# Cross-attention: ctx loaded twice instead of turned on TensorE

## The edit

The host lays out ctx a second time as `ctxN`, with 96 rows per batch: the 77 keys, the last 13 again, and 6 rows of zeros. It is loaded into a tile of its own behind x. The turns on TensorE, GpSimd's laying out of columns and the tile `ctx_ps` go. The high part of ctx is now three ScalarE copies from SBUF, made after the completion of the probabilities; the low part is a GpSimd subtraction in place of a VectorE one. The freed bank gives `pT_ps` two buffers. The order on VectorE changes too: two adds and the reciprocal now stand ahead of the two subtractions for the probabilities.

```diff
...
 
         x_sb = [sbuf(f"x_sb{s}", [P, T, C, P]) for s in range(UNROLL)]
         ctxT_sb = [sbuf(f"ctxT_sb{s}", [P, C, K]) for s in range(UNROLL)]
+        ctxN_sb = [sbuf(f"ctxN_sb{s}", [S, C * P]) for s in range(UNROLL)]
         identity = sbuf("identity", [P, P])
         neg_max = [sbuf(f"neg_max{s}", [P, T]) for s in range(2)]
         exps = [sbuf(f"exps{s}", [P, T, K]) for s in range(2)]
...
         inv_sum = [sbuf(f"inv_sum{s}", [P, T]) for s in range(2)]
 
         probs = [sbuf(f"probs{s}", [P, T, P]) for s in range(2)]
-        ctx_cols = [sbuf(f"ctx_cols{s}", [P, C, P]) for s in range(2)]
-
         pT = [[sbuf(f"pT{s}_{n}", [P, R], F32R) for n in range(2)] for s in range(2)]
         ctx = [[sbuf(f"ctx{s}_{n}", [P, C * P], F32R) for n in range(2)] for s in range(2)]
 
         scores = [psum(f"scores{s}", [P, 512]) for s in range(2)]
-        pT_ps = psum("pT_ps", [P, 512])
-        ctx_ps = psum("ctx_ps", [P, 512])
+        pT_ps = [psum(f"pT_ps{s}", [P, 512]) for s in range(2)]
         context = [psum(f"context{c}", [P, R]) for c in range(C)]
 
         x_loaded = [semaphore(f"x_loaded{s}") for s in range(UNROLL)]
         ctx_loaded = [semaphore(f"ctx_loaded{s}") for s in range(UNROLL)]
+        rows_loaded = [semaphore(f"rows_loaded{s}") for s in range(UNROLL)]
         first_loaded = [None] + [semaphore(f"first_loaded{t}") for t in range(1, T)]
         stored = [semaphore(f"stored{s}") for s in range(UNROLL)]
         identity_zeroed = semaphore("identity_zeroed")
...
         exps_ready = semaphore("exps_ready")
         inv_sum_ready = semaphore("inv_sum_ready")
         probs_ready = semaphore("probs_ready")
-        ctx_cols_ready = semaphore("ctx_cols_ready")
         probs_turned = semaphore("probs_turned")
-        ctx_turned = semaphore("ctx_turned")
 
         ctx_high_ready = semaphore("ctx_high_ready")
         ctx_low_ready = semaphore("ctx_low_ready")
...
                 sp.dma_start(ctxT_sb[b.slot][:], ctxT[b.index]).then_inc(ctx_loaded[b.slot], DMA)
                 if b.offset > 0:
                     sp.dma_start(x_sb[b.slot][:], xT[b.index]).then_inc(x_loaded[b.slot], DMA)
-                    return
-
-                for t in range(T):
-                    sp.dma_start(x_sb[0][:, t], xT[0, :, t]).then_inc(first_loaded[t] if t else x_loaded[0], DMA)
+                else:
+
+                    for t in range(T):
+                        sp.dma_start(x_sb[0][:, t], xT[0, :, t]).then_inc(first_loaded[t] if t else x_loaded[0], DMA)
+                sp.dma_start(ctxN_sb[b.slot][:], ctxN[b.index]).then_inc(rows_loaded[b.slot], DMA)
 
             def store_by_chunk(b):
 
...
             pool.wait_ge(identity_zeroed, 1)
             nc.gpsimd.affine_select(out=identity[:], in_=identity[:], compare_op=ALU.not_equal, fill=1.0,
                                     base=0, pattern=[[-1, P]], channel_multiplier=1).then_inc(identity_ready, 1)
-
-            def arrange_ctx(b):
-
-                cols, source = ctx_cols[b.parity], ctxT_sb[b.slot]
-                nc.gpsimd.tensor_copy(cols[:, :, 0:K], source[:])
-                nc.gpsimd.tensor_copy(cols[:, :, K:K + Z], source[:, :, 2 * Q:K])
-                nc.gpsimd.tensor_copy(cols[:, :, 3 * Q:P], source[:, :, 0:Q]).then_inc(ctx_cols_ready, 1)
 
             def wait_for_sums(b):
                 if b.offset >= 2:
...
                                                    scale.to_broadcast(list(source.shape)), ALU.mult)
                 last.then_inc(probs_ready, 1)
 
+            def low_ctx(b):
+
+                stack0, stack1 = ctx[b.parity]
+                pool.wait_ge(ctx_high_ready, b.index + 1)
+                nc.gpsimd.tensor_tensor(stack1[0:K, :], ctxN_sb[b.slot][0:K, :], stack0[0:K, :].bitcast(F32),
+                                        ALU.subtract).then_inc(ctx_low_ready, 1)
+
             def step(i, t):
-
-                b = Batch(i, t + 1)
-                pool.wait_ge(ctx_loaded[b.slot], b.round * DMA + DMA)
-                if t >= 1:
-                    pool.wait_ge(ctx_turned, b.index - 1)
                 wait_for_sums(Batch(i, t))
                 normalise(Batch(i, t))
-                arrange_ctx(b)
-
-            pool.wait_ge(ctx_loaded[0], DMA)
-            arrange_ctx(Batch(0, 0))
-            steps(pool, step, end=B - 1)
-            wait_for_sums(Batch(0, B - 1))
-            normalise(Batch(0, B - 1))
+                if t >= 1:
+                    low_ctx(Batch(i, t - 1))
+
+            steps(pool, step, end=B)
+            low_ctx(Batch(0, B - 1))
 
         @block.tensor
         def _(pe):
 
             pe.wait_ge(identity_ready, 1)
 
-            pe.wait_ge(pads_zeroed, 6)
+            pe.wait_ge(pads_zeroed, 4)
 
             def score(b):
                 pe.wait_ge(ctx_loaded[b.slot], b.round * DMA + DMA)
...
                                                 ctxT_sb[b.slot][:, c, :], start=(c == 0), stop=(c == C - 1))
                 last.then_inc(scores_ready, 1)
 
-            def turn_ctx(b):
-                pe.wait_ge(ctx_cols_ready, b.index + 1)
-                if b.offset >= 1:
-
-                    pe.wait_ge(ctx_low_ready, b.index)
-                for c in range(C):
-                    last = nc.tensor.transpose(ctx_ps[:, c * P:(c + 1) * P], ctx_cols[b.parity][:, c, :],
-                                               identity[:])
-                last.then_inc(ctx_turned, 1)
-
             def turn_probs(b):
                 pe.wait_ge(probs_ready, b.index + 1)
-                if b.offset >= 1:
-
-                    pe.wait_ge(probs_stacked, b.index)
+                if b.offset >= 2:
+
+                    pe.wait_ge(probs_stacked, b.index - 1)
                 for t in range(T):
-                    last = nc.tensor.transpose(pT_ps[:, t * P:(t + 1) * P], probs[b.parity][:, t, :],
+                    last = nc.tensor.transpose(pT_ps[b.parity][:, t * P:(t + 1) * P], probs[b.parity][:, t, :],
                                                identity[:])
                 last.then_inc(probs_turned, 1)
 
...
                     last.then_inc(context_ready, 1)
 
             def step(i, t):
-                if t >= 1:
-                    turn_ctx(Batch(i, t - 1))
                 score(Batch(i, t))
                 if t >= 1:
                     turn_probs(Batch(i, t - 1))
...
                     attend(Batch(i, t - 2))
 
             steps(pe, step, end=B)
-            turn_ctx(Batch(0, B - 1))
             attend(Batch(0, B - 2))
             turn_probs(Batch(0, B - 1))
             attend(Batch(0, B - 1))
...
 
             def high_ctx(b):
                 stack0, stack1 = ctx[b.parity]
-                act.wait_ge(ctx_turned, b.index + 1)
+                rows = ctxN_sb[b.slot]
+                act.wait_ge(rows_loaded[b.slot], b.round * DMA + DMA)
                 if b.offset >= 2:
 
                     act.wait_ge(context_ready, b.index * C - C)
-                copy(stack0[:], ctx_ps[:])
-                copy(stack1[3 * Q:P, :], ctx_ps[Q:2 * Q, :]).then_inc(ctx_high_ready, 1)
+                copy(stack0[0:S, :], rows[:])
+                copy(stack0[3 * Q:P, :], rows[0:Q, :])
+                copy(stack1[3 * Q:P, :], rows[Q:2 * Q, :]).then_inc(ctx_high_ready, 1)
 
             def high_probs(b):
                 act.wait_ge(probs_turned, b.index + 1)
-                copy(pT[b.parity][1][:], pT_ps[:]).then_inc(probs_high_ready, 1)
+                copy(pT[b.parity][1][:], pT_ps[b.parity][:]).then_inc(probs_high_ready, 1)
 
             def complete_probs(b):
 
                 act.wait_ge(probs_low_ready, b.index + 1)
-                copy(pT[b.parity][0][0:K, :], pT_ps[0:K, :]).then_inc(probs_stacked, 1)
+                copy(pT[b.parity][0][0:K, :], pT_ps[b.parity][0:K, :]).then_inc(probs_stacked, 1)
 
             def exponentiate(b):
 
...
                 last.then_inc(exps_ready, 1)
 
             def step(i, t):
-                if t >= 1:
-                    high_ctx(Batch(i, t - 1))
-                    high_probs(Batch(i, t - 1))
                 exponentiate(Batch(i, t))
                 if t >= 1:
+                    high_probs(Batch(i, t - 1))
                     complete_probs(Batch(i, t - 1))
+                    high_ctx(Batch(i, t - 1))
 
             steps(act, step, end=B)
             high_ctx(Batch(0, B - 1))
...
         def _(dve):
 
             for s in range(2):
-                for tile in (probs[s][:, :, K + Z:3 * Q], ctx_cols[s][:, :, K + Z:3 * Q], ctx[s][1][2 * Q:3 * Q, :].bitcast(F32)):
+                for tile in (probs[s][:, :, K + Z:3 * Q], ctx[s][1][2 * Q:3 * Q, :].bitcast(F32)):
                     nc.vector.memset(tile, 0.0).then_inc(pads_zeroed, 1)
 
             def add(b, c):
...
 
                 return nc.vector.tensor_tensor(out, value, high.bitcast(F32), ALU.subtract)
 
-            def low_ctx(b):
-                stack0, stack1 = ctx[b.parity]
-                if b.offset >= 2:
-
```

(42 more changed lines are left out.)

## What the kernel has to compute

```python
scores = jnp.einsum('brd,bfd->brf', x, ctx)
weights = jax.nn.softmax(scores, axis=-1)
context = jnp.einsum('brf,bfd->brd', weights, ctx)
return x + context
```

## Baseline

| what | before |
|---|---|
| time, median of 3 (lowest to highest) | 429.15 us (426.16 to 429.31) |
| span of the profiled execution | 423.2 us |
| TensorE matmul busy | 408.0 us (96%) |
| VectorE busy | 344.2 us (81%) |
| ScalarE busy | 224.9 us (53%) |
| GpSimd busy | 134.1 us (32%) |
| DMA | 144.45 MB, mean 341 GB/s, queue q1 93.0% of 16 engines' span |

### One profiled run, no edit

The page is one execution under the profiler, slowest core; times in us unless marked ns, Lnnn a source line. Parts: engine busy times, 40 slices in busy tenths (PEclk is TensorE's granted clock), DMA queues, the critical chain, the costliest instruction groups (busy, mean ns, idle before and its releaser), DMA issues.

```text
span 423.2 us, 9921 instructions
## 1 busy us (share of the span) xinstructions
PE 408.0 (96%) x3072; PEld 382.4 (90%) x3072; DVE 344.2 (81%) x582; ACT 224.9 (53%) x769; POOL 134.1 (32%) x390
## 2 busy tenths in 40 slices
PE   4999999999999999999999999999999999999991
PEld 4999999999999999999999999999999999999971
DVE  1178888888888888888888888888888898888885
ACT  1265645555555565555555556556455555555651
POOL 1132332333233233233223323323323332332330
PEclk9999999999999999999999999999999999999998
DMA  7997999999999999999999999999999999964438
GB/s 266 418 414 268 387 358 357 366 368 354 349 390 353 352 378 357 354 363 365 357 356 377 353 343 391 354 353 371 361 343 375 366 364 343 385 249 198 186 130 280
DMA packets 32027, 144.45 MB, mean 341 GB/s; under 512 B 3216, under 2 KB 15504, under 8 KB 16016
## 3 DMA queue, kind: packets, MB, share of 16 engines
q1 hardware_dynamic: 32016, 144.32, 93.0%
HBM read 77.20 MB, written 67.11 MB: 341 GB/s over the span
## 4 chain that ended last, share of the span: by engine, by line
PE 96%; DVE 1%; DMA 1%; issue 0%; ACT 0%; DVEq 0%; SPq 0%
PE scores L252 55%; PE context L285 27%; PE pT_ps L272 7%; PE ctx_ps L262 7%; DMA x_sb<-xT 1%; DVE x_sb L364 1%; DVE pT L369 1%; ACT pT L308 0%; DVEq L74 0%; SPq L149 0%; DVE inv_sum L403 0%
## 5 line engine op out<-in xcount | busy, mean ns | idle before, releaser
L252 PE MATMUL scores<-ctxT_sb,x_sb 128*128 128x77 f32 x2048 | 243.1, 278 | 5.8 <-DMA x_sb<-xT 5.8
L252 PEld LDWEIGHTS scores<-ctxT_sb,x_sb 128*128 128x128 f32 x2048 | 240.3, 196 | 5.8 <-issue 5.8
L364 DVE TENSOR_TENSOR x_sb<-context,x_sb 128x512 f32<-128x512 f32 x256 | 170.5, 688 | 29.2 <-PE context L285 25.1
L308 ACT ACTIVATE pT<-pT_ps 128x512 fp32r<-128x512 f32 (+1 forms) x128 | 76.3, 596 | 177.6 <-DVE pT L369 95.6
L215 POOL TENSOR_TENSOR probs<-exps,inv_sum 128x308 f32<-128x308 f32 (+2 forms) x192 | 82.9, 460 | 273.9 <-DVE inv_sum L403 273.9
L285 PE MATMUL context<-pT,ctx 128*128 128x512 f32 x512 | 133.5, 402 | 3.7 <-DVE x_sb L364 3.7
L285 PEld LDWEIGHTS context<-pT,ctx 128*128 128x128 f32 x512 | 91.2, 189 | 20.7 <-issue 4.1
L369 DVE TENSOR_TENSOR pT<-pT_ps,pT 64x512 fp32r<-64x512 f32 (+1 forms) x128 | 88.4, 691 | 5.6 <-ACT pT L308 1.6
L336 ACT ACTIVATE exps<-scores,neg_max 128x77 f32<-128x77 f32 x256 | 79.5, 331 | 11.4 <-DVE neg_max L395 11.4
L308 ACT ACTIVATE ctx<-ctx_ps 128x512 fp32r<-128x512 f32 (+1 forms) x128 | 75.0, 586 | 0.8
L369 DVE TENSOR_TENSOR ctx<-ctx_ps,ctx 77x512 fp32r<-77x512 f32 x64 | 43.9, 687 | 20.4 <-ACT ctx L308 20.4
(11 more groups left out here) (9 smaller groups left out, 2.2 us busy)
## 6 DMA issues: line engine op xcount, KB each, us to landing
x_sb<-xT SPq DMA_DIRECT2D x63, 1024.0 KB, 6.5
outT<-x_sb SPq DMA_DIRECT2D x62, 1024.0 KB, 4.7
ctxT_sb<-ctxT SPq DMA_DIRECT2D x64, 154.0 KB, 4.6
outT<-x_sb SPq DMA_DIRECT2D x8, 256.0 KB, 3.5
x_sb<-xT SPq DMA_DIRECT2D x4, 256.0 KB, 4.8
```

The costliest lines, as they stand in the source:

```text
L252: last = nc.tensor.matmul(tiles(scores[b.parity])[:, t, :], x_sb[b.slot][:, t, c, :], ctxT_sb[b.slot][:, c, :], start=(c == 0), stop=(c == ...
L308: return nc.scalar.activation(out, in_, ACT.Copy)
L364: nc.vector.tensor_tensor(x, context[c][:].rearrange("p (t r) -> p t r", t=T), x, ALU.add).then_inc(chunk_added, 1)
```

## A guess before measuring

It took a loop of waits from one attend to the next as the bound, 7.3 us a batch, 1.05 over 6.24; 62 batches add 65 us, 429 becoming about 493. It predicted 490 us, range 462 to 508.

## Measured

Slower: a run takes 20.8% more time than it did.

| | before | after |
|---|---|---|
| time, median | 429.23 us (426.16 to 429.45) | 515.39 us (514.89 to 517.24) |
| ratio to before | | 1.2075, 95% interval 1.2015 to 1.2135 |
| span of the profiled execution | 423.2 us | 513.1 us |
| TensorE matmul busy | 408.0 us, 96% | 417.8 us, 81% |
| DMA | 144.45 MB, 341 GB/s | 157.04 MB, 306 GB/s |

The changed kernel is 86 us slower by these two medians. The profiled execution of the kernel before was a quicker one than they suggest: every execution that is on record with both figures took about 1.8 us more than its span, so the span of 423.2 us belongs to a time of about 425.0 us.

What follows compares the result with a forecast made beforehand.

Steps and rivals of the forecast that it cites:

- this loop: From one attend through VectorE, ScalarE and GpSimd to the next: 7.3 us a batch, 1.05 over 6.24, TensorE idling over 1 us.
- One turn of the loop: Sum from attend to attend: 0.75, 1.35, 0.2, 1.4, 0.6, 1.75, about 1.0 and handovers about 0.25, together 7.3 us.
- 1.75 us for the three ScalarE copies: ScalarE's copies for the high part of ctx, at 0.59 us each.
- 1.0 us for GpSimd's subtraction: GpSimd's subtraction of 512 elements for ctx, about 1.0 us, from three multiplies over 488 elements taking 1.30 us.
- the adds with the reciprocal: On VectorE after the attend's start: two adds 1.35 us and the reciprocal 0.2 us.
- The price of the second load: DMA: 197 KB more per batch at 365 GB/s is 0.54 us, period near 6.8 us, hidden under the loop, perhaps stretching it.
- The way in which it might have ended on the other side: High part and GpSimd's subtraction overlap, DMA exceeds 365 GB/s: 5.8 us period, about 401 us; faster 0.06, within 1% 0.04.

## Looking back

### Why the prediction was wrong in its size and right in its mechanism

**The main cause.** The kernel became 86 us slower, 515.39 for 429.23 us (90 us against the 425.19 us of 13 more executions of the kernel before), because the change closed a loop between batches: an attend waits for GpSimd's low part of ctx, that for ScalarE's copies, those for the completing copy, that for two subtractions on VectorE, those for two adds, and those for the attend before. One turn of it takes 7.47 us, where TensorE's work had set 6.24. With the ctx copies and GpSimd's subtraction moved to the front of their engines' steps, and nothing left out, the kernel took 429.32 us. With the two adds alone taken out of the loop, by putting them behind the two subtractions on VectorE, it took 461.26 us.

**The prediction named this loop** and priced it at 7.3 us a batch. It added that to 493 us and forecast 490 us in a range of 462 to 508, and 515 lies outside. The direction, the place (TensorE idle ahead of the attend) and the mechanism were as forecast. The step that failed is the size of its sum: one term was too small, and two things that cost time were not in it:

- *One turn of the loop.* It had 1.75 us for the three ScalarE copies, sized by the copies from PSUM (586 ns each), and 1.0 us for GpSimd's subtraction, sized by its multiplies (1.30 us for three over 488 elements). The copies took 1.90 us (624 ns each, from SBUF) and the subtraction 1.26 us for 512 elements. That is 0.41 us too little; the adds with the reciprocal (1.41 us where it had 1.55) and the completing copy (0.49 us until the next copy began, where it had 0.6) gave most of 0.24 back. 7.47 less 7.3 is 0.17 us, times 61 batches 10 us. The Trainium skill (GPSIMD Engine Reference, 3.1 Elementwise) gives about 2.6 cycles an element for GpSimd with two inputs; by our estimate from that page, at the 1.2 GHz that its example uses, 512 elements are 1.1 us before the cost of the instruction itself, and the trace's 1.26 agrees. The Trainium skill also (ScalarE: Activation LUTs, What ACT_TABLE_LOAD costs) gives 186 + 0.833 x N ns for an activation with immediate scale and bias, by our estimate from that page 612 ns at 512 elements, near the 618 and 627 ns measured.
- *The drain.* The sum counted steady batches alone, each 1.05 us longer. Before, the last gap but one between attends was 3.40 us, as there was nothing left to score. After, it was 7.41 us: a loop of waits does not get shorter when the work between runs out. That is 4.0 us.
- *The clock.* The prediction left TensorE's clock at full speed. Of 61 gaps between attends 10 were 7.87 to 8.23 us and not 7.47, 6.2 us in all. Nine of them began with an attend at a granted clock of 0.53 to 0.56, the lower of its two levels (1.2 and 2.4 GHz) for most of the attend. The tenth is the first of the kernel: its attend took 3.76 us where later ones take 2.1, though the profile gives the clock as 1.00 there. The last gap was 7.44 us for 5.68 before: it began with an attend of 3.78 us at a granted clock of 0.50, behind an idle time of 5.28 us. That is 1.8 us more, and 8.0 us with the ten.

The spans bear the account out: 513.1 less 423.2 is 89.9 us. The loop gives 61 x (7.475 - 6.24) = 75.3, the ten long gaps 6.2, the drain 4.0, the last gap 1.8, and a later first attend (27.93 for 25.75) with what follows the last one 2.6. The medians of the times differ by a little less, 86.2, since the four executions behind the 429.23 us took longer than the profiled one; against the 425.19 us of the 13 others the difference is 90.2.

Its 62 batches of 1.05 us make 65 us, which on 429 is 494 and not 493; it then stepped down to 490, with no row behind it, and put the upper end 15 us above the 493. For a sum whose largest terms stood for instructions that the old trace did not have, that was narrow.

**The price of the second load.** The prediction held that 197 KB more a batch would stay hidden behind the loop. That was right: with the second layout of ctx loaded for the first ten batches only and nothing else changed, the kernel took 514.62 us. It estimated a period near 6.8 us where DMA sets it, at 365 GB/s. With the ctx parts made early and all loads kept, DMA carried 378 GB/s and the period was 6.48 us, and the batches loaded ahead kept even that away until about 192 us.

**The way in which it might have ended on the other side** was said to be the loop not holding and DMA having rate to spare, for 401 us. The loop opens by the order of instructions alone. The rate to spare was not there: at 5.79 us a batch the loads and stores of 2.45 MB would need 423 GB/s, and DMA carried 378. Only with the second load left out after ten batches as well did the kernel take 402.08 us at 5.79 us a batch. So taking the turns of ctx off TensorE is worth 0.45 us a batch, as the rows had it. The second load takes it all back and 4 us more, even when the order is mended (429.32 us against 425.19 before), and the order as changed costs 86 us more.

### What to carry to other kernels

When work moves to another engine, write down what each moved instruction now stands behind on that engine, and follow the chain until it meets itself: a loop over one batch sets the period, however idle every engine in it is. The sign to look for afterwards is a period that repeats to 0.01 us with no engine full; the cure is to issue work whose inputs are ready (here the ctx parts, which need no result of the batch) ahead of the work that waits. Size the terms of such a loop by instructions of the same engine and the same memory, add the drain, and leave room above for TensorE's clock once it has gaps (here 8 us).

### What the runs showed of the hardware that was not expected

- A DMA share of 1.00 is no ceiling. Before, it stood beside 362 to 366 GB/s in the middle of the run, and at 10 to 20 us a share of 1.02 beside 422. With the turns gone and the second load left out a share of 1.00 to 1.02 stood beside 417 GB/s for 40 us, then 367 for 80 us and 382 for 200 us. So the share does not tell how much more could be carried; what sets the rate at that share stays open. The Trainium skill (DMA: Bandwidth & Descriptors, Bandwidth) gives 425 GB/s for a load of 16 MB from HBM on a single core; the 417, of loads and stores of 1 MB and less, comes near it.
- TensorE's clock fell in the middle of the changed kernel although its idle gaps there were only 1.4 us a batch, and it was 81% busy: mean 0.957 over the changed kernel, 0.997 before, 0.994 in the kernel of 402.08 us, where it had no gaps until the last batches. In the kernel with the adds behind the subtractions (461.26 us) the idle gaps ahead of attends were 0.1 to 1.2 us and the clock stayed at 1.00 until 441 us. In the changed kernel the falls came in some batches only, though their neighbours had the same gaps; what picks them stays open.
- ScalarE's copies of 512 elements in the changed kernel took 618 to 627 ns from SBUF and 586 ns (before, for ctx) from PSUM, though other copies from PSUM took 592 to 608. The three in a row from SBUF started 0.63 and 0.64 us apart, so none overlaps the next, while the first of them started 0.10 us before the copy from PSUM ahead of it ended.
